# Sixteen heads of attention: their loops over pairs of heads written out on four engines

**Profiler page.** The page is one execution under the profiler, slowest core; times in us unless marked ns, Lnnn a source line. Parts: engine busy times, 40 slices in busy tenths (PEclk is TensorE's granted clock), DMA queues, the critical chain, the costliest instruction groups (busy, mean ns, idle before and its releaser), DMA issues. The chain is left out here.

```text
span 2635.7 us, 46411 instructions
## 1 busy us (share of the span) xinstructions
PE 2535.1 (96%) x12866; PEld 1542.3 (59%) x12866; DVE 1927.6 (73%) x4321; ACT 1406.5 (53%) x2729; POOL 170.2 (6%) x524
## 2 busy tenths in 40 slices
PE   6799999999999999999999999999979999999998
PEld 3445555455545555555554554555358888888887
DVE  7598887788878878878887887877554766566554
ACT  1206666666666666666666666666742333323331
POOL 3000100101001010010100101001000000000000
PEclk9959999999999999999999999999989999999999
DMA  5977303023030230312303113030010000010000
GB/s 180 264 233 230 47 3 46 12 36 46 1 47 11 36 46 1 46 19 29 46 1 47 19 28 46 2 46 6 17 28 25 33 9 27 31 33 31 11 1 17
DMA packets 60990, 120.85 MB, mean 46 GB/s; under 512 B 10000, under 2 KB 41232, under 8 KB 57872
## 3 DMA queue, kind: packets, MB, share of 16 engines
q1 hardware_dynamic: 60736, 117.72, 21.1%
HBM read 83.09 MB, written 45.35 MB: 49 GB/s over the span
## 5 line engine op out<-in xcount | busy, mean ns | idle before, releaser
L649 DVE TENSOR_REDUCE a_part_max<-ps 128x1 f32<-128x512 f32 (+3 forms) x2176 | 1279.2, 638 | 325.0 <-PE ps L729 320.7
L616 ACT ACTIVATE a_probs<-ps 128x512 f32<-128x512 f32 (+3 forms) x2304 | 1124.0, 565 | 662.4 <-PE ps L771 662.0
L771 PE MATMUL ps<-q_stack,k_stack 128*128 128x512 f32 (+3 forms) x2304 | 929.0, 413 | 28.0 <-issue 19.5
L729 PE MATMUL ps<-k_stack,q_stack 112*128 112x512 f32 (+3 forms) x2304 | 869.9, 401 | 21.1 <-DMA k_stack<-qk_parts 18.4
L771 PEld LDWEIGHTS ps<-q_stack,k_stack 128*128 128x128 f32 x2304 | 431.3, 190 | 584.4 <-ACT a_probs L616 492.5
L752 PE MATMUL ps<-a_probs,a_v 128*32 128x512 f32 (+3 forms) x4608 | 592.7, 569 | 0.0
L729 PEld LDWEIGHTS ps<-k_stack,q_stack 112*128 112x128 f32 x2304 | 448.7, 196 | 132.8 <-DVE a_part_max L649 28.4
L1152 PE MATMUL ps<-q_stack,ffn_h 128*128 128x512 f32 x1024 | 400.7, 391 | 0.0
L1152 PE MATMUL ps<-k_stack,ffn_h 128*128 128x512 f32 x1024 | 398.7, 389 | 0.0
L593 POOL TENSOR_SCALAR_AFFINE_SELECT a_probs<-a_probs 128x128 f32<-128x128 f32 x512 | 147.8, 294 | 1756.7 <-ACT a_probs L616 1753.8
L1152 PEld LDWEIGHTS ps<-q_stack,ffn_h 128*128 128x128 f32 x1024 | 192.2, 188 | 40.0
(11 more groups left out here) (83 smaller groups left out, 1126.4 us busy)
## 6 DMA issues: line engine op xcount, KB each, us to landing
q_stack<-qk_parts SPq DMA_DIRECT2D x60, 256.0 KB, 10.4
k_stack<-qk_parts SPq DMA_DIRECT2D x60, 256.0 KB, 12.1
qk_parts<-p_hi SPq DMA_DIRECT2D x8, 1024.0 KB, 4.2
qk_parts<-p_lo SPq DMA_DIRECT2D x8, 1024.0 KB, 6.6
v_rows<-p_vst SPq DMA_DIRECT2D x8, 1024.0 KB, 7.8
a_v<-v_rows SPq DMA_DIRECT2D x16, 512.0 KB, 17.4
ffn_h<-raw_h SPq DMA_DIRECT2D x2, 4096.0 KB, 22.2
p_xin<-in_x SPq DMA_DIRECT2D x8, 512.0 KB, 8.2
```

The source lines that it names most:

```text
L616: nc.scalar.activation(probs[:, n % N_PROBS, c0:TOK], ps[:, PSUM_SCORES + n % N_SCORES, c0:TOK], ACT.Exp, scale=SCALE).then_inc(probs_made, 1)
L649: last = nc.vector.tensor_reduce(part_max[:, sb_, t0 // TOK:t0 // TOK + 1], ps[:, bank, col:col + w - on], AX.X, ALU.max)
L729: mm = nc.tensor.matmul(ps[:, bank, col:col + w], q_st[0:K_MAX, sb_ * P:(sb_ + 1) * P], k_st[0:K_MAX, t0:t0 + w], start=True, stop=True)
L771: nc.tensor.matmul(ps[:, PSUM_SCORES + n % N_SCORES, c0:TOK], k_st[:, kb * P:(kb + 1) * P], q_st[:, j * TOK + c0:(j + 1) * TOK], start=Tru ...
```

**Starting point.**

- time, median of 3 runs: 2641.88 us (2641.06 to 2642.45)
- profiled execution, own time: 2637.43 us
- its span, instructions: 2635.7 us, 46411
- TensorE (PE) busy: 2535.1 us (96%)
- VectorE (DVE) busy: 1927.6 us (73%)
- ScalarE (ACT) busy: 1406.5 us (53%)
- GpSimd (POOL) busy: 170.2 us (6%)
- granted TensorE clock, mean: 0.976
- instruction transfers, two queues: 2.10 and 1.03 MB
- all hardware_dynamic transfers: 117.72 MB

**Reference program.**

```python
def attn(x, w_q, b_q, w_k, b_k, w_v, b_v, w_o, b_o):
    q, k, v = (split_heads(x @ w + b) for w, b in ((w_q, b_q), (w_k, b_k), (w_v, b_v)))   # [1, 16, 4096, 16]
    scores = jnp.einsum('bhsd,bhtd->bhst', q, k) / 4
    scores = jnp.where(causal, -jnp.inf, scores)
    out = jnp.einsum('bhst,bhtd->bhsd', softmax(scores), v)
    return merge_heads(out) @ w_o + b_o

def ffn(x, ...):                         # tlin(x, w, s) = (x @ w.T) * s, w of -1, 0, 1
    h = silu(tlin(x, w1_w, w1_s)) * tlin(x, w2_w, w2_s)
    h = gelu(tlin(h, h1_w, h1_s))
    h = gelu(tlin(h, h2_w, h2_s))
    return tlin(h, w3_w, w3_s)

x = x + layernorm(attn(layernorm(x)))
x = x + layernorm(ffn(layernorm(x)))
```

**Change tried.** The loop over pairs of heads is replaced, on TensorE, ScalarE, VectorE and GpSimd, by the sixteen heads one after the other. There the head number is a Python integer in every head, and the semaphore values are constants. SyncE keeps its loop. The work of a head is the same.

```diff
@@ -443,6 +443,12 @@
     head(H - 1, 1)
 
 
+def heads_written_out(head):
+
+    for h in range(H):
+        head(h, h % 2)
+
+
 def store_values(sp, attn_d, den_d, values_sb, h, half, columns, stored):
...
@@ -593,7 +599,7 @@
...
-                heads(pool, head)
+                heads_written_out(head)
 
             @block.scalar
...
@@ -625,7 +631,7 @@
...
-                heads(act, head)
+                heads_written_out(head)
                 copy_out(H - 1, 1, slice(0, P), NQ)
 
             @block.vector
@@ -711,7 +717,7 @@
...
-                heads(dve, head)
+                heads_written_out(head)
                 chain = Chain(dve, checked, 0)
...
@@ -801,7 +807,7 @@
...
-                heads(pe, head)
+                heads_written_out(head)
                 values(H - 1, 1, NQ - 1)
```

**Outcome.** The edit saved 1.1% of the run time.

The changed kernel takes 2613.28 us, the median of four runs (2612.31 to 2614.65), against 2641.47 us for the kernel before on the same chip: 28.2 us less, a ratio of 0.9894 with a 95% interval of 0.9879 to 0.9909. Between the two profiled executions the span shortens by 25.1 us, from 2635.7 to 2610.6 us; the one before, at 2637.43 us, was some 4 us quicker than the median of its kernel.

A forecast was written before the change was run, and what follows sets the result against it. The prediction took TensorE, busy 96% of the span, to bound the attention stage. Six jumps, each 3.42 us of pause plus 1.52 us of low clock, gave 29.6 us; 2641.9 - 29.6 = 2612 us, range 2604 to 2622.

The forecast's parts named there:

- Six issue waits are the six jumps: TensorE, 200 to 1930 us: six waits, 19.5 us in all, were taken for the back jumps of a seven-turn loop.
- Register arithmetic counts for nothing: Inside the heads: register arithmetic for semaphore values leaves too, but TensorE shows no idle time at it; counted as nothing.
- The low clock is the second part of the price: After each jump: granted clock 0.53, so first to second group of scores takes 3.96 us against 2.44, 1.52 us more.
- All on TensorE's path: Attention stage: the whole 29.6 us saving lies on TensorE's path; the other engines, written out as well, keep their slack.
- SyncE loads a head ahead, so it stays out of the sum: Borders of heads: SyncE's loop stays, but it loads a head ahead; no cost was counted.
- one border for all: The step at one jump, 3.99 us against 0.57 inside a turn, gave 3.42 us of pause for each of six.
- The forecast's other side: At 15 borders of heads, late fetch of straight code costs 4.9 us each: 2686 us; slower by over 0.2%: 0.04.

The follow-up runs named there:

- run 12: Not a label: in "the same run 12 of the 14 heads", 12 counts heads; the run is turns of four heads against the kernel before, 2623.28 us.

**Why the prediction was right, and where it was not exact.**

The cause that was forecast is the cause. The attention of heads 1 to 14 ran as a loop of seven turns, and each of the six back jumps stopped TensorE, the engine that bounds the stage (96% busy), for 2.9 to 3.7 us, 19.5 us in all. For the 3.6 us behind each pause TensorE's granted clock was 0.53 or 0.54, about the lower level of 1.2 GHz, so that the stretch to the second group of scores took 3.96 us instead of 2.44 at the first jump. Written out, the six pauses and the low clocks are gone: 2613.3 us against 2641.5, 28.2 us less, where 29.6 us less and 2612 us were forecast.

Step by step:

- *Six issue waits are the six jumps.* With turns of four heads, so with two jumps, the kernel had exactly two such waits, 6.5 us, and took 2623.3 us against 2639.7.
- *Register arithmetic counts for nothing.* In the same run 12 of the 14 heads kept it, and more than half of the gain was there (16.4 of 28.2 us). It is not the main cause; that it costs nothing at all is not shown as closely.
- *The low clock is the second part of the price.* At the first border that had been a jump the stretch takes 2.43 us at a granted clock of 1.00. With TensorE alone written out it stopped for 1.42 to 1.62 us at the six borders: behind five of these stops the next matmuls kept 0.40 us and the granted clock 1.00, behind the longest, of 1.62 us, it was 0.53 over the next 3.6 us.
- *All on TensorE's path.* True for its own jump: with the other three engines written out and TensorE looping, the kernel took 2638.2 us against 2639.7, no difference. But not the whole truth, and the prediction did not say it: with TensorE alone written out it took 2619.3 us, as TensorE then stood about 1.5 us at each of the six borders for ScalarE, which was still in its own jump. Written out on one engine the change would have left 5.5 to 7.6 us behind (by the two ratios of the changed kernel, 2639.7 x 0.9894 to 0.9902 is 2611.7 to 2613.8 us). Its rows give about 5: 9.0 us of waits for ScalarE and 1.5 us for the one low clock, less 5.7 us, as the waits for the next head's loads were 2.5 instead of 8.2 us.
- *SyncE loads a head ahead, so it stays out of the sum.* This step was wrong. The loads are asked for a head ahead, but arrive just in time. The pause had given the loads of every second head a start of about 4 us over the head itself; without it the waits for them rose from 5 to 13 and from 3.0 to 8.2 us, 5.2 us given back. When SyncE issued the loads ahead of the eight stores that used to stand before them, the waits fell to 0.4 us and the kernel took 2603.0 us, 11.7 us less than the changed kernel beside it.
- *The size.* The prediction took one border for all: 3.42 us of pause, 20.5 us for six; recorded were 19.5. With 9.1 us for the low clocks that is 28.6 us, less 5.2 given back 23.4. From the start of head 1 to that of head 15 the two traces differ by 25.8 us (1524.5 against 1498.7). Of the 2.4 us between, 1.0 can be two stops of the kernel before at the place of the loads that the trace puts down to VectorE's sequencer; the rest is open. The spans differ by 25.1 us and the times by 28.2, whose interval, 24 to 32 us, holds all of these but the 23.4; a second measurement of both kernels gave 26.6 us less (2614.7 against 2641.2). The sum left out what the pause had covered and the other engines' jumps, and took 3.42 us for a pause where the mean was 3.25; that the forecast came so near is in part luck.

The forecast's other side, straight code that is fetched too late, did not show: in its sixteen heads the changed kernel has no wait for "issue" at a matmul of TensorE.

What is in a pause was read from the transfers, and not tested by itself. In each of the six, instructions are fetched: one block of 16 KB for TensorE and two of 8 KB for other engines. In one turn of the loop, from one branch to the next, the trace records 2938 instructions of TensorE (1160 of them matmuls, 1160 loads of weights and 613 of register work), 704 of VectorE, 662 of ScalarE, 194 of GpSimd and 176 of SyncE. SyncE still loops, and its step over the jump is only about 0.4 us longer than over a border inside a turn (522.13 to 522.91 us against 415.37 to 415.74, from the end of a store to the first load). The Trainium skill, "Advanced Engine Details and Errata", section "Sequencer and Instruction Queues", gives an instruction cache of 32 KB for an engine and 128 KB for TensorE, in lines of 16 KB or 256 instructions; by that, as an estimate, 2048 instructions fit on TensorE and 512 on another engine, so turns of 2938, 704 and 662 do not fit, and turns of 194 and 176 do. The trace agrees in that blocks are fetched at the jump and SyncE's jump is short; TensorE's block is 16 KB too, but it differs on the other queue, where a block is 8 KB. The same section gives, for control flow, about 51 ns for a branch and 108 ns for a compare-and-branch; the 3.3 us of a jump here is far more, so nearly all of it is something else than the branch. That a body small enough would jump without a pause on TensorE was not tried.

**What to carry to other kernels.**

Look in the waits of the bounding engine for "issue" that comes as often as a loop jumps back; where the body is long, price it with the low clock behind it (here 4.7 us a jump), and write the loop out, or make its turns longer, on every engine that feeds the bounding one, since the next slowest jump steps into the place of the first. Then look at what the pause was covering: loads that had just made it will be late, and issuing them before stores that nobody waits for was here worth another 11.7 us.

**What the runs showed of the hardware.**

- A back jump over some 2900 instructions stops TensorE for 2.9 to 3.7 us. With TensorE written out, ScalarE and VectorE, over some 700 each, stood 2.6 and 2.5 us at the same border, about 1.9 and 1.7 us of it their own jump; SyncE, over 176, lost about 0.4 us.
- Straight code did not fall behind: sixteen heads without a loop showed no wait for "issue" at TensorE's matmuls, and the kernel moved fewer instruction bytes than with the loop (2.35 against 3.13 MB), while it executed 8474 instructions fewer. How much of the one comes from the other was not tested.
- Pauses of 2.9 to 3.7 us left TensorE at a granted clock of 0.53 or 0.54 over the next 3.6 us, six times of six. Of six stops of 1.42 to 1.62 us one did the same, the longest; so a wait half as long as a jump can cost a low clock too.
